# Turning the attention outputs of two units together instead of one unit at a time

**Trace summary.** The page is one execution under the profiler, slowest core; times in us unless marked ns, Lnnn a source line. Parts: engine busy times, 40 slices in busy tenths (PEclk is TensorE's granted clock), DMA queues, the critical chain, the costliest instruction groups (busy, mean ns, idle before and its releaser), DMA issues.

```text
span 1214.7 us, 27630 instructions
## 1 busy us (share of the span) xinstructions
PE 1174.9 (97%) x8021; PEld 534.8 (44%) x8021; DVE 950.3 (78%) x2139; ACT 756.4 (62%) x1461; POOL 945.3 (78%) x564
## 2 busy tenths in 40 slices
PE   5899999999999999999999999999999999997898
PEld 2244444444444444444444444444444444445675
DVE  7876787878888787878787887887888878768762
ACT  4166666676666667666666676666666666664453
POOL 4387989898988888898989898887888888883321
PEclk9699999999999999999999999999999999999999
DMA  5334444444444344344444344443444444330000
GB/s 131 102 77 98 99 91 101 97 96 95 105 93 107 84 107 93 85 96 97 99 91 106 87 107 91 109 96 89 91 97 97 90 88 91 77 70 18 18 26 26
DMA packets 55609, 106.84 MB, mean 88 GB/s; under 512 B 6132, under 2 KB 25044, under 8 KB 55572
## 3 DMA queue, kind: packets, MB, share of 16 engines
q0 software_dynamic: 18784, 67.70, 29.4%
q1 hardware_dynamic: 36006, 38.35, 9.8%
q10 hardware_dynamic: 782, 0.33, 0.1%
HBM read 22.21 MB, written 8.39 MB: 25 GB/s over the span
## 4 chain that ended last, share of the span: by engine, by line
PE 85%; DVE 8%; issue 3%; DVEq 1%; ACT 0%; POOL 0%; POOLq 0%
PE out_bank L1149 33%; PE col_bank L1139 18%; PE row_bank L1120 17%; PE den_bank L986 5%; DVE rowmax L1314 3%; DVE att_all L375 3%; PE down_bank L1576 2%; PE turn_bank L995 2%; PE turn_bank L240 1%; PE mid_bank L1596 1%; DVE norm_normed L570 1%; PE den_bank L1003 1%; PE turn_bank L251 1%; DVEq L375 1%; PE out_bank L1566 1%
## 5 line engine op out<-in xcount | busy, mean ns | idle before, releaser
L1314 DVE TENSOR_REDUCE rowmax<-row_bank 128x1 f32<-128x512 f32 x1024 | 662.0, 684 | 191.0 <-PE row_bank L1120 187.5
L1264 ACT ACTIVATE prob<-col_bank 128x512 f32<-128x512 f32 x1024 | 554.7, 594 | 287.8 <-PE col_bank L1139 285.9
L1149 PE MATMUL out_bank<-prob,v_op 128*64 128x512 f32 x2048 | 531.9, 593 | 0.2 <-ACT prob L1264 0.2
L1423 POOL TENSOR_TENSOR quad<-prob 128x1024 f32<-128x1024 f32 x128 | 301.9, 2359 | 107.2 <-ACT prob L1264 104.8
L1423 POOL TENSOR_TENSOR addend<-prob 128x1024 f32<-128x1024 f32 x128 | 310.9, 2429 | 34.6 <-ACT prob L1264 33.1
L1120 PE MATMUL row_bank<-k_op,q_op 72*64 72x512 bf16 x2048 | 325.8, 386 | 7.6 <-DVE rowmax L1314 5.6
L1139 PE MATMUL col_bank<-q_op,k_op 74*64 74x512 bf16 x2048 | 317.2, 383 | 0.1
L1139 PEld LDWEIGHTS col_bank<-q_op,k_op 74*64 74x64 bf16 x2048 | 114.7, 109 | 253.0 <-ACT prob L1264 197.9
L1120 PEld LDWEIGHTS row_bank<-k_op,q_op 72*64 72x64 bf16 x2048 | 120.6, 109 | 151.2 <-DVE rowmax L1314 63.3
L1149 PEld LDWEIGHTS out_bank<-prob,v_op 128*64 128x64 f32 x2048 | 151.0, 136 | 64.5 <-issue 1.9
L1428 POOL DMA_DIRECT2D quad<-addend x128 | 111.1, 868 | 0.6 <-POOL addend L1423 0.6
(11 more groups left out here) (207 smaller groups left out, 808.6 us busy)
## 6 DMA issues: line engine op xcount, KB each, us to landing
quad<-addend POOLq DMA_DIRECT2D x128, 512.0 KB, 4.6
k_op<-k_parts SPq DMA_DIRECT2D x63, 144.0 KB
q_op<-q_parts SPq DMA_DIRECT2D x189, 48.0 KB
v_op<-v_all SPq DMA_DIRECT2D x32, 256.0 KB, 6.0
q_parts<-along_parts SPq DMA_DIRECT2D x11, 192.0 KB, 2.8
k_parts<-along_parts SPq DMA_DIRECT2D x33, 64.0 KB, 2.1
out<-y_out SPq DMA_DIRECT2D x8, 256.0 KB, 2.3
q_op<-max_rows SPq DMA_DIRECT2D x64, 4.0 KB
```

The lines of the kernel that those rows point to most:

```text
L1149: last = nc.tensor.matmul(out_bank[ih * VW:(ih + 1) * VW, :], v_op[slot // 2][:, t, :], outs.halves(prob[:, t, :])[:, :, ih, :], start=(t ...
L1264: nc.scalar.activation(prob[:, t, h * HALF:(h + 1) * HALF], col_bank[h][:, :], ACT.Exp).then_inc(exp_done, 1)
L1314: nc.vector.tensor_reduce(rowmax[:, parity, t, h:h + 1], row_bank[h][:, :], AX.X, ALU.max).then_inc(max_done, 1)
L1423: pool.tensor_tensor(dst, prob[:, 2 * k, :], prob[:, 2 * k + 1, :], ALU.add).then_inc(pair_done, 1)
```

**Old kernel.**

- time, median of 3 (lowest, highest): 1217.85 us (1217.34, 1218.06)
- the profiled execution, its own time: 1216.8 us
- its span in the trace: 1214.7 us
- granted clock of TensorE, mean: 0.99 of full speed
- TensorE busy: 1174.9 us, 97% of the span
- VectorE busy: 950.3 us, 78%
- GpSimd busy: 945.3 us, 78%
- ScalarE busy: 756.4 us, 62%
- chain that ended last: PE 85%, DVE 8%, issue 3%

**Computes.**

```python
q = _lin(xn, Wq, bq).reshape(b, n, H, HD) / np.sqrt(HD)
k = _lin(xn, Wk, bk).reshape(b, n, H, HD)
score = jax.nn.softmax(jnp.einsum('bihd,bjhd->bhij', q, k), axis=-1)
v = _lin(xn, Wv, bv).reshape(b, n, R, HD)            # R = 8, HD = 8
out = jnp.einsum('bhij,bjrd->bihrd', score, v)
qv = _lin(xn, Wqv, bqv).reshape(b, n, H, 1, QK) / np.sqrt(QK)
comp = softmax(concatenate([qv, out]) @ Ws.T + bs, axis=3)
out = (comp * out).sum(axis=3).reshape(b, n, DIM)
...
```

**Modification.** Step 6 of an odd unit turns no output any more. Step 6 of each even unit turns those of the two units before it: the older one from `outT0` into a borrowed bank (`logit_bank` in slot 0, `den_bank` in slot 2), the younger from `outT1` into `turn_bank`. ScalarE takes the first in step 6 and the second in step 7. The turn of the denominators stays in slot 1, step 6. The last group also turns one output in slot 3, and the last unit's output is turned behind the loop as before. Some waits are moved to fit.

```diff
-        self.outT, self.denT = sb("outT", [P, HALF]), sb("denT", [P, HALF])
+        self.outT, self.denT = [sb(f"outT{n}", [P, HALF]) for n in range(2)], sb("denT", [P, HALF])
...
-    def turn_out(self, pe, u):
+    def turn_out(self, pe, u, parity, bank):
         pe.wait_ge(self.outT_ready, u + 1)
         for c in range(TB // 2):
-            last = self.nc.tensor.transpose(self.turn_bank[:, c * P:(c + 1) * P], self.outT[:, c * P:(c + 1) * P],
+            last = self.nc.tensor.transpose(bank[:, c * P:(c + 1) * P], self.outT[parity][:, c * P:(c + 1) * P],
                                             self.res.identf[:, :])
...
-    def take_out(self, act, u, known_free=False):
+    def take_out(self, act, u, parity, known_free=False):
         if not known_free:
-            act.wait_ge(self.out_turned, u)
+            act.wait_ge(self.out_turned, u - 1)
...
# TensorE, in each step of a unit
-                            elif not (first and s < 2):
+                            elif s % 2 == 1 and not (first and s == 1):
                                 pe.wait_ge(mix_in_ready, u - 1)
+                            elif s % 2 == 0 and not first:
+                                pe.wait_ge(mix_in_ready, u - 2)
                             turn_max(u + 1, (s + 1) % 2)
-                        if t == 6 and before:
-                            pe.wait_ge(max_rows_ready, u + (1 if last and s == SLOTS - 1 else 2))
-                            if last and s == SLOTS - 1:
-                                pe.wait_ge(ffw.scale_ready, 2)
-                            outs.turn_out(pe, u - 1)
-                            if s == 1 and not first:
-                                outs.turn_den(pe, G - 1)
+                        if t == 6 and s % 2 == 0 and before:
+                            if s == 0:
+                                pe.wait_ge(mix.weight_ready, G)
+                                outs.turn_out(pe, u - 2, 0, logit_bank)
+                            else:
+                                if not first:
+                                    pe.wait_ge(mix.den_ready, G)
+                                outs.turn_out(pe, u - 2, 0, outs.den_bank)
+                            pe.wait_ge(max_rows_ready, u + 2)
+                            outs.turn_out(pe, u - 1, 1, turn_bank)
+                        if t == 6 and last and s == SLOTS - 1:
+                            pe.wait_ge(max_rows_ready, u + 1)
+                            pe.wait_ge(ffw.scale_ready, 2)
+                            outs.turn_out(pe, u - 1, 0, turn_bank)
+                        if t == 6 and s == 1 and not first:
+                            outs.turn_den(pe, G - 1)
                         if t == 0 and (s == 3 or s == 1 and not first):
-                            if s == 3 and not first:
-                                pe.wait_ge(mix.den_ready, G)
+                            if s == 3:
+                                pe.wait_ge(mix_in_ready, u - 1)
                             outs.denominators(pe, u - 3, (s - 3) % SLOTS)
...
# ScalarE, in each step of a unit
                         if t == 0 and before:
-                            outs.take_out(act, u - 1, first and s == 1)
-                        if t == 7 and before:
-                            if s == 1 and not first:
+                            outs.take_out(act, u - 1, (s + 1) % 2, first and s < 3)
+                        if s % 2 == 0 and t == 6 and before:
+                            if s == 2 and not first:
                                 act.wait_ge(att_done, G)
-                            outs.take_turned(act, u - 1, G if s > 0 else G - 1, (s - 1) % SLOTS)
+                            outs.take_turned(act, u - 2, G if s > 0 else G - 1, (s - 2) % SLOTS,
+                                             outs.den_bank if s > 0 else logit_bank)
+                        if s % 2 == 0 and t == 7 and before:
+                            outs.take_turned(act, u - 1, G if s > 0 else G - 1, (s - 1) % SLOTS, turn_bank)
...
```

More of the change, by code:

```diff
@@ L394, in mix @@
     def mix(self, pool, G):
-        pool.wait_ge(self.weight_ready, G + 1).then_inc(self.stood, 1)
+        pool.wait_ge(self.weight_ready, G + 2).then_inc(self.stood, 1)
         pool.tensor_tensor(
@@ L1005, in turn_den, with take_turned @@
         last.then_inc(self.mix.den_turned, 1)
-    def take_out(self, act, u, known_free=False):
+    def take_out(self, act, u, parity, known_free=False):
         if not known_free:
-            act.wait_ge(self.out_turned, u)
+            act.wait_ge(self.out_turned, u - 1)
         act.wait_ge(self.pv_done, TB * u + TB)
-        self.nc.scalar.activation(self.outT[:, :], self.out_bank[:, :], ACT.Copy).then_inc(self.outT_ready, 1)
-    def take_turned(self, act, u, G, slot):
+        self.nc.scalar.activation(self.outT[parity][:, :], self.out_bank[:, :], ACT.Copy).then_inc(self.outT_ready, 1)
+    def take_turned(self, act, u, G, slot, bank):
         act.wait_ge(self.out_turned, u + 1)
         self.nc.scalar.activation(self.mix.mix_in[:, ds(G % 2, 1), :, slot, :].rearrange("p g e w -> p (g e) w"),
-                                  self.turn_bank[:, :].rearrange("p (e w) -> p e w", w=VW),
+                                  bank[:, :].rearrange("p (e w) -> p e w", w=VW),
                                   ACT.Copy).then_inc(self.mix.mix_in_ready, 1)
@@ L1210, in group @@
                         if last and (s, t) == (3, 0):
-                            pe.wait_ge(mix.weight_ready, GROUPS - 1)
+                            pe.wait_ge(mix.weight_ready, GROUPS)
                             joined.turn(pe, 0, logit_bank)
@@ L1217, in group @@
                             joined.project(pe, 0, logit_bank)
+                        if along and (s, t) == (2, 2) and not first:
+                            pe.wait_ge(mix_in_ready, u - 2)
                         if along and (s, t) == (2, 2):
-                            pe.wait_ge(mix_in_ready, u - 1)
                             project.qk(pe, G)
@@ L1269, in group @@
                         if t == 0 and before:
-                            outs.take_out(act, u - 1, first and s == 1)
-                        if t == 7 and before:
-                            if s == 1 and not first:
+                            outs.take_out(act, u - 1, (s + 1) % 2, first and s < 3)
+                        if s % 2 == 0 and t == 6 and before:
+                            if s == 2 and not first:
                                 act.wait_ge(att_done, G)
-                            outs.take_turned(act, u - 1, G if s > 0 else G - 1, (s - 1) % SLOTS)
+                            outs.take_turned(act, u - 2, G if s > 0 else G - 1, (s - 2) % SLOTS,
+                                             outs.den_bank if s > 0 else logit_bank)
+                        if s % 2 == 0 and t == 7 and before:
+                            outs.take_turned(act, u - 1, G if s > 0 else G - 1, (s - 1) % SLOTS, turn_bank)
+                        if last and (s, t) == (3, 7):
+                            outs.take_turned(act, u - 1, G, SLOTS - 2, turn_bank)
                         if t == 1 and s == 1 and not first:
@@ L1306, in _ @@
             joined.copy(act, 1)
-            outs.take_out(act, U - 1)
+            outs.take_out(act, U - 1, 1)
         @block.vector
@@ L1390, in _ @@
             dve.sem_inc(att_done, 1)
+            dve.sem_inc(mix.weight_ready, 1)
             dve.memset(max_parts[:, :, :], 0.0)
@@ L1606, in step @@
                     pe.wait_ge(mix.mix_in_ready, U - 1)
-                    outs.turn_out(pe, U - 1)
+                    outs.turn_out(pe, U - 1, 1, outs.turn_bank)
                 if isinstance(k, int) and k == 2:
@@ L1655, in step @@
                 if isinstance(k, int) and k == 1:
-                    outs.take_turned(act, U - 1, G, SLOTS - 1)
+                    outs.take_turned(act, U - 1, G, SLOTS - 1, outs.turn_bank)
                 if live(k - 1):
```

**Predicted.** TensorE was taken to bound the attention loop except where VectorE's extra reductions fall. 0.78 us in each of 15 groups, 11.7 us, less something under 1 us for the first group, gave about 1228 us, range 1220 to 1232.

**Outcome.** Run time went up by 0.76%.

| | before | after |
|---|---|---|
| time, median | 1217.91 us (1217.34 to 1218.06) | 1227.82 us (1224.69 to 1228.28) |
| ratio | | 1.0076, 95% interval 1.0061 to 1.0091 |
| the profiled execution, its own time | 1216.8 us | 1227.41 us |
| its span | 1214.7 us | 1225.5 us |

A forecast was written before the change was run, and what follows sets the result against it.

The forecast's parts named there:

- A second set costs 0.49 us each in slots 0 and 2: Step 6 of units 0 and 2 of each group: TensorE sets the pace, so each group pays 0.98 us.
- Slot 3 gives back nothing: Unit 3 of each group: TensorE's row scores wait for VectorE, so arriving earlier only waits longer; counted as 0.
- Slot 1 gives back 0.2 us: Unit 1 of each group: VectorE waits only 0.18 us for TensorE, so about 0.2 of 0.49 us comes back.
- The sum of 0.78 us a group: Attention loop: 0.98 paid less 0.2 returned, in the 15 groups with a group before them: 11.7 us slower.
- the first group: First group of four units: without VectorE's extra reductions, it wins back something under 1 us.
- The way to the other side: Unit 3's time returns in full: each group gains 0.24 us, 1214 us; chance of over 0.2% faster, 0.06.
- The second buffer and bank free no one: Step 6: ScalarE's copies are as many as before and its waits are not what ends last, so no gain.

**Why the prediction was right.**

**The main cause.** The change is slower by 9.9 us (1227.82 us against 1217.91) because it moves transposes out of steps behind which TensorE waits for VectorE anyway (all of it in slot 3, in part in slot 1) into steps in which TensorE sets the pace. That was the forecast. In a middle group of the traces the two steps that gained a set grew by 0.87 us together, and what came back in slots 1 and 3 was 0.26. With VectorE's two long reductions cut short in both kernels, which leaves out part of their sums, the changed kernel took 1209.87 us and the old one 1210.47: the cost was gone, though the whole gain that the freed time would allow did not come, as in many groups a transfer became the last wait. And one extra set of four transposes in each of 14 groups of the old kernel cost 6.4 us in slot 0 (1224.15 us) and nothing clear of noise in slot 3 (1218.47 against 1217.74).

**A second set costs 0.49 us each in slots 0 and 2.** Right in kind, a little too large. The step with one set took 2.43 and 2.46 us, with two 2.86 and 2.90, so 0.44 us; both together are 0.87 us a group where 0.98 was forecast. The 0.49 was the distance between the starts of two sets in the old trace, and the distance from start to start in the new one is 0.49 as well (526.01 to 526.50). What a set adds to the step is less than that. The old trace had it already: the step of slot 1 with two sets took 2.90 us and those with one set 2.43 to 2.46.

**Slot 3 gives back nothing.** Right. Its step 6 fell from 2.46 to 1.73 us, and the step in which TensorE waits for VectorE, two steps on, grew from 2.27 to 3.03 us. The sum of the two changes is +0.03 us. VectorE ran without a gap through 2.02 us of output reduction and the row maxima on both sides of it, before and after.

**Slot 1 gives back 0.2 us.** Right in kind, too small: its step 6 fell by 0.44 us and step 1 of slot 2, three steps on, grew by 0.15, so 0.29 came back. The forecast let VectorE's extra work end with slot 1. It reaches into slot 2: there VectorE still had a reduction of 0.42 us and the row maxima without a gap (544.39 to 546.00 us of the old trace). With the long reduction of slot 1 cut short, this step took 1.84 us in the changed kernel, as in the old one.

**The sum of 0.78 us a group.** These two terms were both sized against the change, so the group came out at +0.56 to +0.64 us. Over the 15 groups that was 9.4 us (970.30 to 979.66) where 11.7 was forecast. In the first group, which has no such reductions, something under 1 us was to come back. Its three steps that differ sum to -1.03 us, and the group went from 64.12 to 63.25. Its length alone shows little: in three other kernels with the old code there it took 63.70 to 65.25 us. The loop as a whole took 8.5 us more (1034.42 to 1042.91).

**What the total owes to something else.** That the forecast of 1228 us lies so close to the measured 1227.8 is in part luck. Its terms give about 10.7 us (11.7 less about 1 for the first group), and the loop took 8.5 more. In the profiled executions 2.2 us more were lost outside the loop: 0.7 ahead of it, which is within what kernels with the same code there show (their loops began at 52.2 to 53.2 us), and 1.5 behind it, where a short stretch at 1.2 GHz fell on matmuls with no wait behind them to take it up. No step of the prediction had that. How much of it is in the median is not known, since only one execution of each kernel has a trace, and the four runs of the changed kernel lie between 1224.69 and 1228.28 us.

**The way to the other side, 1214 us, if slot 3's time came back in full.** It did not, and the runs say why: it needs a VectorE that keeps up. Where VectorE did, in groups 12 to 14 with the short reductions, the change gained 0.30 us a group, close to the 0.24 that this rival was priced at.

**The second buffer and bank free no one.** Right: TensorE's steps with two sets had the same length in the changed kernel, with its two banks and moved waits, as in the old kernel with a set done twice into one bank, 2.86 us.

**What to carry to other kernels.**

Before moving work on the busiest engine, ask of both places, the one it leaves and the one it enters, who sets the pace there; 97% busy over the whole span does not answer that. The sign is on the other engine: where VectorE runs from one reduction to the next with no idle time, removing work from TensorE was worth nothing here, and adding some was free as long as it fitted into the wait (0.44 us into a step that was 0.54 longer than a plain one). There the long reduction is the first thing to try to move or spread out. The Trainium skill ("Perfetto Trace Analysis", section "Optimization Strategies") advises this second half: when the matmul engine is idle waiting for others, work on those. Here cutting two reductions short saved 7.3 us in the old kernel and 18 in the changed one. What spreading them without leaving anything out would bring was not tried.

**What the runs showed of the hardware.**

- Four more 128x128 float32 transposes behind four others lengthened the step by 0.43 to 0.44 us, 0.11 us each, though the profile lists 0.27 us for one: they overlap, and the price is read from the starts of the steps. The Trainium skill ("TensorE: Matmul & The Clock Gate", section "Back-to-back issue gap") gives about 81 ns for a sustained load and matmul of 128 columns; the trace has 0.11 us for these, and the trace decides.
- A short half-clock stretch behind the loop cost nothing in one execution, where TensorE then waited 0.17 us for ScalarE instead of 1.48, and about 1.5 us in the other, where it fell on matmuls of 1.92 us in place of 1.02.
- In the changed kernel with the two reductions cut short, a DMA of 4 KB took 4.2 us from issue to release and was the last wait of a step that took 2.06 us in place of 1.75. Why it took so long was read from the order of transfers and not tested.
